# Attention: a second engine reads half of the score pairs, with a new table of fillers

**Profiler page.** How to read it: one execution, slowest core, us unless ns; L and a number is a source line. 1 busy time by engine, 2 the same in 40 slices (tenths; PEclk the granted TensorE clock), 3 DMA queues, 4 the chain that set the end, 5 groups by cost and what they waited for, 6 DMA issues and landing times.

```text
span 1780.7 us, 56223 instructions
## 1 busy us (share of the span) xinstructions
PE 1591.1 (89%) x23504; PEld 914.1 (51%) x23504; DVE 1147.4 (64%) x2678; ACT 1058.5 (59%) x1953; POOL 519.2 (29%) x411
## 2 busy tenths in 40 slices
PE   4788889883699999999999999999999999999988
PEld 2233333222555575656556555755665575556545
DVE  5766666632467666767766776676667667666754
ACT  2688777872255655564655556555655656565654
POOL 1000000001242523432443435234324533342331
PEclk8899998997799999999999999999999999999999
DMA  3433332333466456545754564565456446645641
GB/s 87 137 110 108 110 106 100 106 101 118 124 176 201 129 152 211 158 142 151 222 147 119 171 209 121 158 214 161 127 170 216 131 124 203 195 114 158 205 120 33
DMA packets 235362, 260.26 MB, mean 146 GB/s; under 512 B 111976, under 2 KB 183272, under 8 KB 234984
## 3 DMA queue, kind: packets, MB, share of 16 engines
q1 hardware_dynamic: 231600, 256.14, 47.4%
q10 hardware_dynamic: 3512, 0.54, 0.2%
HBM read 130.52 MB, written 92.54 MB: 125 GB/s over the span
## 4 chain that ended last, share of the span: by engine, by line
PE 55%; ACT 10%; DVE 5%; issue 3%; POOL 1%; DMA 1%; SPq 0%; DVEq 0%; ACTq 0%; POOLq 0%
PE p_up L1475 15%; PE p_gap L1411 7%; PE p_gap L1388 6%; PE p_down L1454 6%; PE p_gap L1372 5%; PE p_gap L1429 4%; ACT hid L1199 4%; ACT pr L1188 3%; ACT L1199 3%; PE p_gap L1441 3%; PE p_gap L1486 2%; PE p_up L1388 2%; PE p_up L1429 2%; DVE pT L1278 1%; DVE std L1221 1%
## 5 line engine op out<-in xcount | busy, mean ns | idle before, releaser
L1199 ACT ACTIVATE hid<-p_up,cols 128x160 f32<-128x160 f32 (+31 forms) x512 | 330.6, 697 | 468.1 <-PE p_up L1475 467.3
L1164 POOL TENSOR_TENSOR pr<-xa,ker_mask 128x32 f32<-128x32 f32 (+31 forms) x256 | 332.4, 1315 | 495.1 <-DMA xa<-s_scratch 387.0
L378 ACT ACTIVATE e_hid<-p_hid,b1c 128x1024 f32<-128x1024 f32 x256 | 268.7, 1112 | 88.2 <-PE p_hid L662 87.5
L1188 ACT ACTIVATE pr<-pr,nmx 128x80 f32<-128x80 f32 (+31 forms) x512 | 256.3, 502 | 37.5 <-DVE nmx L1303 36.1
L1278 DVE COPY pT<-p_gap 128x512 f32<-128x512 f32 x298 | 201.0, 687 | 91.2 <-PE p_gap L1411 88.6
L1303 DVE CUSTOM_DVE_ANT_0 pr<-p_down,pr 128x80 f32<-128x80 f32 (+31 forms) x512 | 200.1, 428 | 78.7 <-PE p_down L1454 72.7
L1475 PE MATMUL p_up<-ker_rows,w_up 32*64 32x16 f32 (+31 forms) x4096 | 181.8, 408 | 38.3 <-ACT hid L1199 32.8
L1411 PE MATMUL p_gap<-a_ident,pr 128*128 128x128 f32 x1192 | 187.0, 287 | 9.2 <-ACT pr L1188 2.6
L1221 DVE TENSOR_SCALAR std<-p_gap 128x512 f32<-128x512 f32 (+1 forms) x242 | 145.0, 641 | 67.0 <-PE p_gap L1388 64.8
L1388 PE MATMUL p_gap<-kk,raw 64*128 64x512 f32 (+3 forms) x656 | 155.5, 503 | 24.6 <-POOL kk L1140 14.2
L1411 PEld LDWEIGHTS p_gap<-a_ident,pr 128*128 128x128 f32 x1192 | 131.8, 143 | 88.4 <-issue 38.0
(11 more groups left out here) (129 smaller groups left out, 1884.2 us busy)
## 6 DMA issues: line engine op xcount, KB each, us to landing
s_scratch<-std SPq DMA_DIRECT2D x112, 512.0 KB, 3.6
gs<-gT_scratch SPq DMA_DIRECT2D x128, 256.0 KB
rot<-raw_sin SPq DMA_DIRECT2D x256, 128.0 KB, 3.0
s_scratch<-std SPq DMA_DIRECT2D x64, 384.0 KB, 2.5
rsb<-r_scratch SPq DMA_DIRECT2D x128, 128.0 KB, 3.2
xa<-s_scratch SPq DMA_DIRECT2D x8, 512.0 KB, 5.2
xa<-s_scratch SPq DMA_DIRECT2D x8, 496.0 KB, 5.5
xa<-s_scratch SPq DMA_DIRECT2D x8, 480.0 KB, 5.6
```

The lines of the kernel that those rows point to most:

```text
L378: nc.scalar.activation(hid[:, j % AB], p_hid[:, j % HB], ACT.Gelu, bias=b1c[:, ep:ep + 1])\
L1164: nc.gpsimd.tensor_tensor(pr[:, 2 * s:2 * s + 2, w], xa[:, s % RING, :, wx], ker_mask[:, :, wx], ALU.add)\
L1188: nc.scalar.activation(pr[:, t, keys(ib, t)], pr[:, t, keys(ib, t)], ACT.Exp, scale=-1.0, bias=nmx[:, t:t + 1], accum_out=sums[:, t:t + 1] ...
L1199: nc.scalar.activation(hid[:, t // 2 % 2, two, 0:n_keys], p_up[:, two, 0:n_keys], ACT.Gelu, bias=cols[:, 3:4]).then_inc(gelu_done, 1)
```

**Timings so far.**

- median of 3 executions: 1781.38 us (1780.41 to 1785.11)
- the profiled execution: 1782.46 us, span 1780.7 us
- TensorE matmuls busy: 1591.1 us, 89% of the span
- VectorE busy: 1147.4 us, 64%
- ScalarE busy: 1058.5 us, 59%
- GpSimd busy: 519.2 us, 29%
- the chain that ended last: TensorE 55%, ScalarE 10%, VectorE 5%

**Task.**

```python
scores = jnp.einsum('bhid,bhjd->bhij', q, k) * scale
kerple = -p * jnp.log1p(a * dist[None])
...
combined = jnp.concatenate([attn_t, kerple_t], axis=-1)
hdn = jax.nn.gelu(jnp.dot(combined, w1) + b1, approximate=False)
refined = jnp.dot(hdn, w2) + b2
...
scores = scores + kerple[None] + refined
scores = jnp.where(causal[None, None], scores, -jnp.inf)
weights = jax.nn.softmax(scores, axis=-1)
out = jnp.einsum('bhij,bhjd->bhid', weights, v)
```

**Patch.** The second bank (`r = 1`) of 11 of the 22 score pairs of a batch is read by ScalarE, with a Copy that scales, right after the second GELU of the step; VectorE reads the first one as before. The two gap banks have a read semaphore each, and so have the four banks of `p_up` when fillers use them, since two engines now raise them. A score pair in the gap banks no longer rounds the side-bank counter up. Both tables, `PLAN` and the steps of rotation, rope, inverse sums and their stores, are new; the set of fillers for each block is the same.

```diff
@@ -44,47 +44,48 @@
 ROW_GROUPS = P // PE_ROWS
 QK = (0, 2, 1, 3)
 GAPS = 2
-ROTATE_AT = (5, 4, 6, 4)
-ROPE_AT = (5, 4, 6, 6)
-SUMS_AT = (6, 2)
-R_STORE_AT = (7, 3)
+ROTATE_AT = (6, 4, 5, 5)
+ROPE_AT = (6, 6, 6, 4)
+SUMS_AT = (5, 2)
+R_STORE_AT = (7, 2)
 R_LOAD_AT = (7, 3)
 Y_AT = 7
 N_PAIRS = (2, 4, 8, 8)
 PLAN = (
-    (("sc:0", "sc:1* sc:2* pv0"),
-     ("", "sc:3"),
-     ("t1:0 t1:1", ""),
-     ("r1", "t1:2* t1:3 t1:4"),
-     ("", "t1:5 t1:6* qk:0 qk:2 qk:1"),
-     ("", "t1:7 qk:3"),
-     ("pv1", "r0* v:0 v:1"),
-     ("", "t0:0 o* t0:1")),
-    (("", "sc:0 pv0* sc:1 sc:2* sc:3"),
-     ("t1:0", "sc:4"),
-     ("", "sc:5* r1 sc:6* sc:7"),
-     ("t1:1 qk:0", ""),
-     ("qk:2 qk:1", "qk:3"),
-     ("pv1 t0:0 o t0:1 t0:2", ""),
-     ("t0:3", "v:1"),
-     ("r0 v:0", "")),
-    (("sc:0", "sc:1 sc:2* pv0* sc:3"),
-     ("", "sc:4"),
-     ("", "sc:5"),
-     ("", "sc:6"),
-     ("r1 t1:0 t1:1", "sc:7 v:1* qk:0 t1:2"),
-     ("t1:3 qk:2", "qk:1 pv1* qk:3"),
-     ("t0:0", "o t0:1* t0:2 r0"),
-     ("t0:3 v:0 t0:4 t0:5", "")),
-    (("sc:0", "pv0 v:0 v:1* t1:0 t1:1"),
-     ("t1:2", "sc:1* t1:3 qk:0"),
-     ("t1:4", ""),
-     ("r1 qk:2", ""),
-     ("t1:5", "qk:1"),
-     ("", "pv1 t0:0 t0:1 t0:2 t0:3 qk:3 t0:4"),
-     ("t0:5 t0:6", "t0:7"),
-     ("r0", "o")),
+    (("", "sc:0 pv0* t1:0"),
+     ("", "t1:1 t1:2"),
+     ("r1", ""),
+     ("t1:3", "sc:1* t1:4 sc:2* t1:5"),
+     ("sc:3", "t1:6* t1:7* qk:0 qk:2"),
+     ("", "pv1 t0:0"),
+     ("t0:1", "r0 v:0"),
+     ("v:1 qk:1", "qk:3 o")),
+    (("sc:0", "sc:1* v:0* pv0* sc:2"),
+     ("sc:3", "sc:4"),
+     ("sc:5 r1", "sc:6"),
+     ("sc:7", "t1:0* qk:0 qk:2"),
+     ("t1:1 qk:1 qk:3", "pv1 t0:0"),
+     ("", "o t0:1"),
+     ("v:1 r0", ""),
+     ("t0:2 t0:3", "")),
+    (("sc:0", "sc:1* sc:2* pv0 v:1"),
+     ("sc:3 t1:0 t1:1", "sc:4"),
+     ("r1", "sc:5"),
+     ("t1:2", "sc:6* sc:7* qk:0"),
+     ("t1:3 v:0 pv1", "qk:2 o* t0:0* qk:1"),
+     ("t0:1 qk:3", ""),
+     ("r0 t0:2", "t0:3"),
+     ("t0:4", "t0:5")),
+    (("v:1 sc:0", "pv0* t1:0* sc:1"),
+     ("t1:1", "qk:0 t1:2"),
+     ("", "r1 t1:3"),
+     ("", "t1:4 qk:2"),
+     ("", "v:0 qk:1 t1:5* qk:3* pv1 t0:0"),
+     ("o t0:1", ""),
+     ("t0:2 t0:3 t0:4", "t0:5"),
+     ("r0 t0:6 t0:7", "")),
 )
+ACT_SCORES = ((1, 2, 3), (4, 5, 6, 7), (1, 4, 6, 7), ())
 S, SD = 8, 16
 E, I = 16, 64
 EP = E // 2
@@ -851,9 +852,9 @@
         r_stored = sem("r_stored")
         r_loaded = sem("r_loaded")
         gap_fill = sem("gap_fill")
-        gap_read = sem("gap_read")
+        gap_read = [sem(f"gap_read{i}") for i in range(GAPS)]
         side_fill = sem("side_fill")
-        side_read = sem("side_read")
+        side_read = [sem(f"side_read{i}") for i in range(ROW_GROUPS)]
         y_stored = sem("y_stored")
 
         N_KER = 5
@@ -873,18 +874,23 @@
 
         banks, side_before = {}, {}
         used = {"gap": 0, "side": 0}
+        side_uses = [0] * ROW_GROUPS
 
         def gap_bank(key):
             k = used["gap"]
             used["gap"] = k + 1
-            banks[key] = Bank(p_gap[:, k % GAPS, :], gap_fill, gap_read, k + 1, k + 1 + GAPS, gap_read, k + 1)
+            read, use = gap_read[k % GAPS], k // GAPS
+            banks[key] = Bank(p_gap[:, k % GAPS, :], gap_fill, read, k + 1, use + 2, read, use + 1)
 
         def side_bank(key, bank, gelus):
             k = used["side"]
             used["side"] = k + 1
-            banks[key] = Bank(p_up[:, bank, :], side_fill, side_read, k + 1, k + 1, gelu_done, gelus + bank // 2 + 1)
+            side_uses[bank] += 1
+            banks[key] = Bank(p_up[:, bank, :], side_fill, side_read[bank], k + 1, side_uses[bank],
+                              gelu_done, gelus + bank // 2 + 1)
 
         def hand_out():
+            side_last = [0] * ROW_GROUPS
             for j in QK:
                 gap_bank((0, -2, "qk", j, 0))
             for j in range(N_PAIRS[0]):
@@ -895,12 +901,13 @@
             for b in range(B):
                 for ib in range(QB):
                     for s in range(STEPS):
-                        side_before[b, ib, s] = used["side"]
+                        side_before[b, ib, s] = [(i, n) for i, n in enumerate(side_uses) if n > side_last[i]]
+                        side_last = list(side_uses)
                         bank = 0
                         for place in range(2):
                             for kind, k, side in fillers(ib, s, place, *flags(b, ib)):
                                 two = 2 if kind == "sc" else 1
-                                bank = -(-bank // two) * two
+                                bank = -(-bank // two) * two if side else bank
                                 for r in range(two):
                                     key = (b, ib, kind, k, r)
                                     if side:
@@ -1188,7 +1195,19 @@
                     nc.scalar.activation(pr[:, t, keys(ib, t)], pr[:, t, keys(ib, t)], ACT.Exp, scale=-1.0,
                                          bias=nmx[:, t:t + 1], accum_out=sums[:, t:t + 1]).then_inc(exp_done, 1)
 
+            def score_read(bank, j, b, ib):
+
+                n, heads, slot = (ib + 1) * P, heads_of(ib), j % STD_SLOTS
+                used = stored_at(b, ib, slot) + 16 * (j // STD_SLOTS)
+                if used:
+                    act.wait_ge(s_stored[slot], used)
+                act.wait_ge(bank.fill, bank.full)
+                nc.scalar.activation(std[:, slot, 0:2 * heads * n].rearrange("p (i r n) -> p r i n", r=2, n=n)[:, 1],
+                                     bank.ps[:, 0:heads * n].rearrange("p (i n) -> p i n", n=n), ACT.Copy,
+                                     scale=HD ** -0.5).then_inc(bank.read, 1)
+
             def step(b, ib):
+                first, more, more2 = flags(b, ib)
                 for t in range(TILES):
                     g = 64 * b + (16 * ib + t)
                     n_keys = n_keys_at(ib, t // 2)
@@ -1198,6 +1217,10 @@
                     two = slice(2 * (t % 2), 2 * (t % 2) + 2)
                     nc.scalar.activation(hid[:, t // 2 % 2, two, 0:n_keys], p_up[:, two, 0:n_keys], ACT.Gelu,
                                          bias=cols[:, 3:4]).then_inc(gelu_done, 1)
+                    for place in range(2 * (t % 2)):
+                        for kind, k, _ in fillers(ib, t // 2, place, first, more, more2):
+                            if kind == "sc" and k in ACT_SCORES[ib]:
+                                score_read(at(b, ib, "sc", k, 1), k, *ahead(b, ib, 1))
                     if t == 1 and not is_first(b, ib):
                         weights_of(*before(b, ib), 1)
                     if t == GT + 1:
@@ -1209,14 +1232,15 @@
         @block.vector
         def _(dve):
             dve.sem_inc(logit_done, 2)
-            dve.sem_inc(gap_read, GAPS)
-            def score_read(two, j, b, ib):
+            for read in gap_read:
+                dve.sem_inc(read, 1)
+            def score_read(two, j, b, ib, halves=2):
 
                 n, heads, slot = (ib + 1) * P, heads_of(ib), j % STD_SLOTS
                 used = stored_at(b, ib, slot) + 16 * (j // STD_SLOTS)
                 if not isinstance(used, int) or used:
                     dve.wait_ge(s_stored[slot], used)
-                for r in range(2):
+                for r in range(halves):
                     dve.wait_ge(two[r].fill, two[r].full)
                     nc.vector.tensor_scalar(
                         std[:, slot, 0:2 * heads * n].rearrange("p (i r n) -> p r i n", r=2, n=n)[:, r],
@@ -1312,7 +1336,8 @@
                     for kind, k, _ in fillers(ib, s, place, first, more, more2):
                         bank = at(b, ib, kind, k)
                         if kind == "sc":
-                            score_read([at(b, ib, "sc", k, r) for r in range(2)], k, *ahead(b, ib, 1))
+                            score_read([at(b, ib, "sc", k, r) for r in range(2)], k, *ahead(b, ib, 1),
+                                       halves=1 if k in ACT_SCORES[ib] else 2)
                         elif kind == "t1":
                             transposed(bank, (ib - 1) % QB + 1, k)
                         elif kind == "t0":
@@ -1463,8 +1488,8 @@
                 def up(s):
 
                     n_keys = n_keys_at(ib, s)
-                    if side_before[b, ib, s]:
-                        pe.wait_ge(side_read, side_before[b, ib, s])
+                    for bank, uses in side_before[b, ib, s]:
+                        pe.wait_ge(side_read[bank], uses)
                     pe.wait_ge(gelu_done, 64 * b + (16 * ib + 2 * s) + 2)
                     for kind, rows in ((1, ker_rows[:]), (0, xa[:, s % RING])):
                         if kind == 0:
```

**Outcome.** The edit cost 5.0% of the run time.

The changed kernel takes 1873.03 us (median of 4, 1863.81 to 1881.61) against 1783.24 us before (median of 4, 1780.41 to 1785.20). The ratio is 1.0504, with a 95% interval of 1.0449 to 1.0558: 5% slower.

A forecast was written before the change was run, and what follows sets the result against it. TensorE was taken to bound the attention part, busy 1247.34 of 1350.00 us with its work unchanged. Gains of 4, 3 and 4 us less about 1 us made 10 us, giving 1771 us, range 1752 to 1790.

The forecast's parts named there:

- some 4 us from the new table: Attention part: the new filler order was to gain some 4 us by placing fillers where ScalarE is busy with exponentials.
- the 103 us in which TensorE stood still: Attention part: TensorE's work stays as it is, so the change can only win back part of its 103 us standstill.
- three waits of together 47.6 us: TensorE's named waits: 32.8 us before the up-projection, 9.8 before score matmuls (both for the GELU), 5.0 for VectorE's score reads.
- The terms on the reads: Gains of 4 us from score waits and some 3 from banks freed earlier, less about 1 for later GELUs.
- the waits for score reads give 4 us: TensorE's score waits: a pair of banks is read sooner, so the gap bank comes back earlier, gaining 4 us.
- the banks that VectorE frees earlier 3: Other banks: VectorE has less to do and frees them earlier, gaining some 3 us.
- later GELUs take 1 back: ScalarE: GELUs that start later behind a score read cost about 1 us.
- of ScalarE and not 58: ScalarE: the 88 moved second-bank reads were to add about 58 us, leaving it below 61% busy.
- The counter-case: ScalarE's reads delay GELUs and exponentials, half of 58 us reaches TensorE, table brings nothing: about 1800 us; slower by over 0.3%: 0.20.
- The Copy cost no table load: ScalarE: a Copy needing its own table would cost another 1.28 us each time, held for unlikely.
- the 0.66 us that I had taken from the GELU: Score reads: a pair of banks read in about 0.66 us, not 1.29, from 1.32 us for two ScalarE activations of similar width.

**Why the prediction was wrong.**

I forecast 1771 us, 0.6% faster, and the kernel became 5% slower. The main cause is the new table of fillers, the order in which score pairs, transposes and projections fill TensorE's gaps: with it alone, and every score read by VectorE, the kernel took 1873.84 us, as slow as the whole change (1873.03 us, before 1783.24 us).

**The step that failed** was the term "some 4 us from the new table, which places fillers where ScalarE is busy with its exponentials". It has the wrong sign and is off by more than 90 us. The forecast never compared the table entry by entry with what each filler waits for. Three places do the harm, once in each of 8 batches (a batch has blocks 0 to 3, a block 8 steps):

- Block 3: a second score pair in step 0. Its store stands ahead of a load in SyncE's order of work, and the projection of the next step needs that load. TensorE waited 15.1 us for it in all. With the load issued first, and nothing else changed, the kernel took 1844.65 us, 28 us less.
- Block 1: transposes placed in the very step in which ScalarE makes the exponentials that they read; TensorE waited 2.35 us a time. With them one step later, and nothing else changed, the kernel took 1858.59 us, 14 us less.
- Block 0: one score pair, not four, beside eight exponentials. With that block's old row back (ScalarE then reading one pair there), the load first and the transposes later, the kernel took 1803.70 us. The 8 blocks 0 together took 281.6 us, where the change had made them grow from 283.3 to 311.6. Which entry of the row does it stays open. TensorE's longest waits in this block are 1.0 and 1.4 us, and about half of the cost is the half clock behind them (0.53 from 1157 to 1164 us): the block took 37.8 us in a batch without this fall and 39.5 to 40.3 us with it, against 35.0 to 36.7 us before.

About 20 us of the 90 stay. In the traces 9 us are left in block 1 and 8 in block 3; they were not followed further.

**A second step failed: that the gain could only come out of the 103 us in which TensorE stood still, and that its busy time was fixed.** The same matmuls took 25.5 us more (1247.34 to 1272.87), and the granted clock fell to half behind most of the stalls: in the 4 us with the wait for the load TensorE was busy for 1.78 us at clock 0.99, in the next 4 us it was busy throughout at 0.58. Standing still rose by 56 us. Both together are the 82 us by which the attention part grew. The clock's part is larger than the 25.5 us. With the three blocks mended, at a mean clock of 0.98 as before the change, the same matmuls took 1231.37 us, so their busy time is not fixed at one clock either; against that kernel the changed one, at 0.95, is busy for 41.5 us more. "TensorE: Matmul & The Clock Gate" of the Trainium skill (Terms) puts the loss at the throttled time times the share of pulses held back. By that rule, an estimate from the mean clocks of the two executions: 201 us at the half level after ((1 - 0.946) x 2 x 1862.0) against 128 before ((1 - 0.964) x 2 x 1780.7), so half of 73, or 36 us. The trace agrees in kind, with its 25.5 and 41.5 us of added busy time on either side.

The forecast also named three waits of together 47.6 us out of the 103 and called the others single pieces of a few microseconds. That reading was loose: one of them is a single wait of 14.2 us for GpSimd, and others are of 0.3 us, once in each batch.

**The terms on the reads came out in number for part of the reads only, and not by the mechanism.** I had said that the waits for score reads give 4 us, the banks that VectorE frees earlier 3, and later GELUs take 1 back. With the old table, and ScalarE reading only in steps without exponentials, the kernel took 1773.70 us against 1781.43 (ratio 0.9962, 0.9943 to 0.9980), near the 6 us net of these three. That is 56 reads and not the 88 of the forecast, so the agreement is in part luck; with all 88 on the old table the kernel was 44 us slower. And in the faster kernel TensorE's wait for VectorE's score reads is 5.4 us, not less than the 5.0 before, and it is the wait for the GELU that fell, from 32.8 to 26.4 us. Why the GELU then comes sooner was not looked into. The 88 reads themselves took 49.2 us of ScalarE and not 58: 32 of them are only 384 wide.

**The counter-case named the wrong part of the change, but it is real.** I had priced ScalarE's reads at the worst at about 1800 us, spread over all 88. Put on the old table the 88 reads took 1827.49 us, and all of the cost came from four of the eleven reads of a batch, those in front of a block of exponentials: with these four back on VectorE it was gone. ScalarE waits for the score matmuls, reads, and only then loads its table and starts the exponentials, 6.1 us after the GELU and not 3.6. "PSUM — Partial Sum Buffer" of the Trainium skill (Engine vs sequencer instructions) calls ScalarE's queue strictly first in, first out: the trace of that kernel agrees, with the table load at 1135.37 us right behind the last read, which ended at 1135.35. The new table takes three of these four reads out of the steps with exponentials and brings one other in (pair 3 of block 0, in step 4), so that two of the eleven stand there; the other is pair 1 of block 2, and the blocks 2 are only 1.5 us longer than before in all. In the new table the reads make no measurable difference (1873.03 us with them, 1873.84 us without), but the table brings the three stalls.

**The Copy cost no table load**, as I had held: ScalarE has 64 loads at the GELU and 64 at the exponentials, 82.1 us each, before and after. "ScalarE: Activation LUTs" of the Trainium skill (Table sets) says that cheap functions such as copy are in every set; the counts agree.

**What to carry to other kernels.**

Read a new order of work entry by entry, and for each piece ask what it waits for and when that starts, on every engine and queue that walks the same order, the one that issues DMAs included. Work that waits for another engine must not stand, in an in-order engine, ahead of a long block on which the pace-setter depends; moving four of eleven reads was the difference between 2.4% slower and 0.4% faster. When one short piece repeats per batch, time each stage by itself in both traces: it tells the place before any experiment. Here it named blocks 0, 1 and 3, and each gave back most of its time when the cause was taken out there.

**What the runs showed of the hardware.**

A stall of TensorE of some 2 us, in a stretch in which it was otherwise busy, was often followed by half clock: 1.78 us busy of 4.00, then clock 0.58 for the next 4 us, and 4.11 busy of 6.50, then 0.53 for 3.5 us. It was not so every time. In the kernel with only the transposes moved, a wait of 2.58 us for the same load was followed by a clock of 1.00, and 4 of its 7 such waits were not followed by a fall. Short waits could be followed by one too: those of 1.0 and 1.4 us in block 0 of the changed kernel in most batches, and two of the 14 waits of 1.2 us of the kernel before from 550 to 1700 us, where its mean clock is 1.00. The mean share of busy time does not tell these kernels apart: with the three blocks mended TensorE was busy for 1068.56 of these 1150 us at a mean clock of 1.00, and with the reads on the old table for 1067.74 us at 0.98, with single waits of up to 3.6 us.

The price of a fall can be read where the same block runs with and without one. In the changed kernel block 3 took 49.4 us with the clock at 1.00 and 51.0 to 51.5 us with a fall, and 46.6 us before the change: some 3 us for the stall, and another 2 us for the clock.

ScalarE reads a bank of 512 scores with a Copy in 0.60 us and one of 384 in 0.49 us, less than the 0.66 us that I had taken from the GELU.
